# K projection of a cross-attention in three fp32r matmuls with a context split on GpSimd

**Profiler page.** How to read it: one execution, slowest core, us unless ns; L and a number is a source line. 1 busy time by engine, 2 the same in 40 slices (tenths; PEclk the granted TensorE clock), 3 DMA queues, 4 the chain that set the end, 5 groups by cost and what they waited for, 6 DMA issues and landing times.

```text
span 275.2 us, 8260 instructions
## 1 busy us (share of the span) xinstructions
PE 253.0 (92%) x3555; PEld 195.3 (71%) x3555; DVE 122.6 (45%) x348; ACT 174.4 (63%) x248; POOL 36.4 (13%) x70
## 2 busy tenths in 40 slices
PE   7897999984999989999998899998898899989996
PEld 2465866862568868668675567686898558979996
DVE  5795245411452213783432018566756315673122
ACT  5468787896178895767989788872443452405441
POOL 4511002230000030010110330101101251010000
PEclk9999999999599999999999999999799999999999
DMA  7379983799109930009979200000000000000000
GB/s 214 89 129 198 251 216 133 126 199 226 31 2 176 212 76 2 2 4 172 214 187 418 92 2 2 2 2 2 0 0 4 1 2 2 0 10 12 0 2 19
DMA packets 4941, 23.63 MB, mean 86 GB/s; under 512 B 1347, under 2 KB 2212, under 8 KB 2788
## 3 DMA queue, kind: packets, MB, share of 16 engines
q1 hardware_dynamic: 4500, 22.83, 34.5%
q10 hardware_dynamic: 402, 0.23, 0.3%
HBM read 9.17 MB, written 0.26 MB: 34 GB/s over the span
## 4 chain that ended last, share of the span: by engine, by line
PE 69%; issue 7%; DVE 6%; ACT 6%; SPq 5%; DMA 3%; POOL 2%; POOLq 0%; ACTq 0%; DVEq 0%
PE ps L1148 17%; PE ps L1134 12%; PE ps L1415 8%; PE ps L1075 6%; PE ps L1082 6%; SPq L379 5%; ACT probs L556 5%; PE ps L1321 3%; PE ps L1395 3%; PE ps L1396 2%; PE ps L1397 2%; DMA kx<-khi 2%; PE ps L1334 1%; PE ps L1362 1%; PE ps L1181 1%
## 5 line engine op out<-in xcount | busy, mean ns | idle before, releaser
L556 ACT ACTIVATE probs<-ps 128x1024 f32<-128x1024 f32 x108 | 104.4, 1027 | 26.2 <-PE ps L1134 26.2
L1148 PE MATMUL ps<-probs,vx 128*9 128x128 f32 x1728 | 58.2, 276 | 0.7 <-issue 0.7
L1134 PE MATMUL ps<-qx,kx 64*128 64x256 f32 x512 | 49.2, 309 | 5.1 <-ACT probs L556 4.1
L1148 PEld LDWEIGHTS ps<-probs,vx 128*9 128x9 f32 x1728 | 43.1, 91 | 13.5 <-issue 5.5
L1134 PEld LDWEIGHTS ps<-qx,kx 64*128 64x128 f32 x512 | 35.4, 188 | 20.1 <-ACT probs L556 9.3
L611 ACT ACTIVATE hid<-ps 128x256 f32<-128x256 f32 x64 | 22.9, 384 | 20.3 <-PE ps L1397 20.1
L1415 PE MATMUL ps<-w,hid 128*128 128x128 f32 x256 | 32.1, 277 | 0.1
L1415 PEld LDWEIGHTS ps<-w,hid 128*128 128x128 f32 x256 | 30.3, 192 | 1.5 <-issue 1.4
L556 ACT ACTIVATE probs_more<-ps 128x1024 f32<-128x1024 f32 x20 | 19.9, 1032 | 9.0 <-PE ps L1134 9.0
L1075 PE MATMUL ps<-ctxT,wkv 97*128 97x512 f32 x32 | 18.1, 658 | 5.6 <-DVE klo L686 4.3
L1395 PE MATMUL ps<-tThi,w1hi 128*128 128x256 f32 x64 | 20.4, 319 | 1.0 <-ACT hid L611 0.4
(11 more groups left out here) (225 smaller groups left out, 291.4 us busy)
## 6 DMA issues: line engine op xcount, KB each, us to landing
kx<-khi SPq DMA_DIRECT2D x32, 256.0 KB, 5.2
kx<-klo SPq DMA_DIRECT2D x16, 256.0 KB, 5.3
w<-in_w SPq DMA_DIRECT2D x2, 2048.0 KB, 11.3
ctxT<-in_ctx SPq DMA_DIRECT2D x3, 768.0 KB, 8.1
kx<-kx SPq DMA_DIRECT2D x1, 1024.0 KB, 9.3
wa<-in_wa SPq DMA_DIRECT2D x1, 960.0 KB, 9.1
ctxT<-in_ctx SPq DMA_DIRECT2D x2, 384.0 KB, 5.4
xb<-in_x SPq DMA_DIRECT2D x1, 256.0 KB, 3.2
```

Source lines behind the costliest of these rows:

```text
L556: nc.scalar.activation(probs_of(b, m).rearrange("p (a n) -> p a n", a=2), score_buf(b, m), ACT.Exp).then_inc(probs_ready, 1)
L1134: last = mm(ps[:, score_bank(b, m) + half, bass.ts(n, PT)], kx[rows, par, g, k:k + P], qx[rows, par, g, 0:PT], start=True, stop=True)
L1148: last = mm(ps[32 * i:32 * i + VW, PO[b], bass.ts(g, T)], vx[:, par, 2 * t + n, GH * g + i, :], probs_of(b, m)[:, bass.ts(i // 2 * 4 + 2 * ...
```

**Starting point.**

- median of 3 runs: 279.03 us (277.32 to 280.12)
- profiled execution, its own time: 277.26 us
- its span: 275.2 us
- TensorE, matmul busy: 253.0 us (92%)
- ScalarE busy: 174.4 us (63%)
- VectorE busy: 122.6 us (45%)
- GpSimd busy: 36.4 us (13%)
- chain that ended last: TensorE 69%, issue 7%, VectorE 6%, ScalarE 6%, SyncE's queue 5%, DMA 3%

**Reference program.**

```python
def _L0_xattn_ref(q, kv, Wq, bq, Wk, bk, Wv, bv, Wo, bo, scale):
    qh = (q @ Wq + bq).reshape(b, lq, H, HD).transpose(0, 2, 1, 3)      # q (4, 128, 128)
    kh = (kv @ Wk + bk).reshape(b, lkv, H, HD).transpose(0, 2, 1, 3)    # kv (4, 2048, 96)
    vh = (kv @ Wv + bv).reshape(b, lkv, H, HD).transpose(0, 2, 1, 3)
    scores = jnp.einsum('bhqd,bhkd->bhqk', qh, kh) * scale[0]
    attn = jax.nn.softmax(scores, axis=-1)
    out = jnp.einsum('bhqk,bhkd->bhqd', attn, vh)
    ...
    return out @ Wo + bo
x = x + _L0_xattn_ref(_layernorm(x, axis=-1), ctx_768, ...)
x = x + _L0_attn_ref(_layernorm(x, axis=-1), ...)
x = x + _L0_ffn_ref(_layernorm(x, axis=-1), ...)
```

**Patch.** Sequences two to four compute K as `wk_hi·ctx_hi + wk_lo·ctx_hi + wk_hi·ctx_lo`, three fp32r matmuls of 512 columns, in place of one fp32 matmul. GpSimd splits the weights once and each chunk of the context before its matmuls, into one pair of buffers, so that a split waits for the matmuls of the chunk before. The order of chunks of the third sequence goes from K first to two V chunks first. Sequence one keeps the fp32 matmul.

```diff
-K_ORDER = {1: "vvvkkkkv", 2: "kkkkvvvv", 3: "vvkkkkvv"}
+K_ORDER = {1: "vvvkkkkv", 2: "vvkkkkvv", 3: "vvkkkkvv"}
@@ placements
+        wk_hi = place("wk_hi", [P, D], F32R)
+        wk_lo = place("wk_lo", [P, D], F32R)
+        part = marks["w1hi"][0] + 12 * 1024
+        ctx_hi = place("ctx_hi", [P, CW], F32R, offset=part)
+        ctx_lo = place("ctx_lo", [P, CW], F32R, offset=part + marks["ctx_hi"][1])
@@ gpsimd, after the addition of bo (L468)
+            def split_ctx(b, c):
+
+                pool.wait_ge(k_proj, CH * b + c)
+                keys = ctxT[0:DC + 1, b % 2, c * CW:(c + 1) * CW]
+                link(pool.tensor_copy(ctx_hi[0:DC + 1, :], keys))
+                pool.tensor_tensor(ctx_lo[0:DC + 1, :], keys, ctx_hi[0:DC + 1, :].bitcast(F32),
+                                   ALU.subtract).then_inc(ctx_split, 1)
+
+            link(pool.tensor_copy(wk_hi[0:DC + 1, :], wkv[0:DC + 1, 0:D]))
+            pool.tensor_tensor(wk_lo[0:DC + 1, :], wkv[0:DC + 1, 0:D], wk_hi[0:DC + 1, :].bitcast(F32),
+                               ALU.subtract).then_inc(ctx_split, 1)
             pool.wait_ge(qx_ready, G)
             for b in range(1, B):
                 if b >= 2:
                     pool.wait_ge(scores_ready, NT * (b - 1))
                 for g in range(G):
                     q_group(pool, b, b % 2, g)
                     pool.wait_ge(qx_ready, G * b + g + 1)
+                pool.wait_ge(in_ctx[b % 2], (16, 16, 32, 32)[b])
+                for c in range(CH):
+                    split_ctx(b, c)
@@ tensor
+            def project_k_split(b, c, out):
+
+                pe.wait_ge(ctx_split, CH * (b - 1) + c + 2)
+                mm(bank(out), wk_hi[0:DC + 1, :], ctx_hi[0:DC + 1, :], start=True, stop=False)
+                mm(bank(out), wk_lo[0:DC + 1, :], ctx_hi[0:DC + 1, :], start=False, stop=False)
+                mm(bank(out), wk_hi[0:DC + 1, :], ctx_lo[0:DC + 1, :], start=False, stop=True).then_inc(k_proj, 1)
@@ chunk
                 elif order[c] == "k":
-                    project_k(b_next, par, done["k"], MISC[b_next])
+                    project_k_split(b_next, done["k"], MISC[b_next])
```

More of the change, by code:

```diff
@@ L162, in build @@
         ident_rows = place("ident_rows", [P, G, P], offset=marks["w1hi"][0] + marks["qs_rep"][1] + marks["wq_rows"][1])
+        wk_hi = place("wk_hi", [P, D], F32R)
[3 more added lines that the diff above has]
+        ctx_lo = place("ctx_lo", [P, CW], F32R, offset=part + marks["ctx_hi"][1])
+        assert part >= marks["ident_rows"][0] + marks["ident_rows"][1]
+        assert part + 2 * marks["ctx_hi"][1] <= marks["w1hi"][0] + marks["w1hi"][1]
         slab_end = at[0]
@@ L230, in build @@
         k_proj, k_hi, k_lo = sem("k_proj"), sem("k_hi"), sem("k_lo")
+        ctx_split = sem("ctx_split")
         v_proj, v_ready = sem("v_proj"), sem("v_ready")
```

**After the run.** The kernel now needs 3.4% more time.

| | before | after |
|---|---|---|
| median | 278.5 us (4 runs, 277.32 to 280.12) | 288.33 us (4 runs, 286.63 to 289.5) |
| profiled execution, span | 275.2 us | 285.8 us |
| TensorE, matmul busy | 253.0 us (92%) | 251.9 us (88%) |
| GpSimd busy | 36.4 us (13%) | 59.9 us (21%) |
| mean granted clock of TensorE | 0.981 | 0.958 |

The change is slower: ratio 1.0344, 95% interval 1.0266 to 1.0422. TensorE's busy time fell by 1.1 us while the span grew by 10.6 us, so the time was lost in waits.

The account below looks back on a forecast made before the run. The prediction took TensorE as the bound, heading the chain of waits with 69%. Its terms, +16.5 + 3 − 4.3 − 3 − 3 = +9.2 us, gave 288.2 us, between 284 and 293, with a 0.91 chance of slower.

Parts of the forecast that it names:

- the gain of the three matmuls: K chunks on TensorE: three fp32r matmuls take about 0.70 us against 1.12, 0.4 us less each, counted as 3 us.
- the standstill of TensorE at the first K chunk of sequence two: TensorE wants the first split at 36.5 us, gets it at 53.0 us and can do nothing else: 16.5 us lost.
- The first split of the context done at 53.0 us: GpSimd, in order: 46.25 + 1.28 (bo addition) + 0.7 (weights' split) + 2.7 (Q groups) + 2.1 (context split) = 53.0 us.
- Slow matmuls behind the standstill, 3 us: TensorE behind the wait for sequence two's first split: slow matmuls cost about 3 us more.
- V first in the third sequence: Before sequence three's second K chunk: the 4.32 us wait goes, and about 3 us of slow matmuls behind it.
- ScalarE's three exps, 3.1 us: Groups on ScalarE: three exps of 1.03 us hold each group to 3.1 us, cutting the matmuls' gain from 5 to 3.
- Later splits fit between chunks: GpSimd's splits after the first, about 2 us each, fit into the 2.3 us of scores and values between chunks.
- The strongest way to the other side: Late weights land before 37 us, GpSimd splits early, only gains stay: about 270 us; chance of faster 0.04.
- The reason given: Against an early split on GpSimd: no sign of it, since the late weights' landing depends on no K chunk.

**Why the prediction was right, and which term was off.**

The prediction, 288.2 us from a sum of +9.2 us, met the measured 288.33 us (+9.8 us, from 278.5). Its mechanism held. The term that failed is the gain of the three matmuls, counted at 0.4 us a chunk where the trace shows 0.17; the others came out within about 1 us, once a slow start of the profiled execution is allowed for. That the sum fits to 0.1 us is luck: the interval of the measured ratio leaves 7.4 to 11.8 us, and the spans of the two profiled executions differ by 10.6 us.

**The main cause is the standstill of TensorE at the first K chunk of sequence two.** GpSimd splits the context only after an addition that waits for weights of a later stage; that addition started at 47.22 us, GpSimd needed 6.7 us for addition, weight split, Q groups and first context split, and TensorE, which runs its instructions in order too, started the K chunk at 54.05 us instead of 36.49. It idled 13.96 us ahead of it, and not the 16.5 us of the prediction, because in this execution it also came to the chunk 3.6 us late, after a stretch at half the clock in sequence one that the change has no part in. With the addition alone moved behind those splits, and the rest of the change kept, the kernel took 271.03 us instead of 288.33; in ratios to the kernel before, 0.9658 instead of 1.0344. The difference of 0.0686 is 19.1 us of 278.5. The prediction had 16.5 us for the standstill and 3 us for the slow matmuls behind it, 19.5 together. The Trainium skill states it as a rule (PSUM — Partial Sum Buffer, "Engine vs sequencer instructions"): the queues of ScalarE, VectorE and GpSimd are strictly first in, first out. The trace agrees: GpSimd sat idle for 19.77 us up to 47.22 us with the split of the K weights behind that addition in its list, and TensorE had read these weights at 8.62 us.

**The first split of the context done at 53.0 us.** It was done at 53.9 us. The addition started 1.0 us later than in the trace before, and the steps took what the prediction took for them: the addition 1.26 us, the weights' split about 0.8, the four Q groups 2.69, the context split 0.61 and 1.26 us.

**Slow matmuls behind the standstill, 3 us.** The granted clock was 0.51 from 54.0 to 59.7 us, the lower of its two levels, 1.2 GHz. The values behind the first K chunk took 2.68 us on the chain of waits where the same step takes 1.43 at the full clock, the K chunk 1.62 instead of 0.89, the scores 1.47 instead of 0.91: 2.5 us in all.

**V first in the third sequence gives 7.3 us back.** It does. In the two traces the lag of the kernel after falls from 19.6 us to 12.5 us in the first two chunks of sequence three, 7.1 us. V first alone, on the kernel before, took 271.82 us against 280.11, 8.3 us less; put back to K first in the kernel with the addition moved, it cost 6.8 us (277.82 against 271.03). What it removes is TensorE's wait for VectorE, which may save the first K chunk only when the copies of the K before have landed, and the stretch at half the clock behind that wait. VectorE's wait for these copies in the kernel before (us in total, times, longest):

```profile
DVE khi L709 <- DMA kx<-khi: 7.4, 1, 7.4
```

**Three matmuls save 0.4 us a chunk, 3 us counted in all: too much.** The step that failed is the pace of three matmuls of 512 columns, taken as 0.70 us from matmuls that follow others of their own kind. The chain of waits of the kernel after shows them (start, length, what):

```profile
59.82 0.43 PE ps L1098
60.25 0.23 PE ps L1099
60.49 0.23 PE ps L1100
60.71 1.43 PE ps L1177 x48
```

The second and third take 0.23 us, but the first 0.43: 0.89 us in place of the 1.06 us of one fp32 matmul on the chain before, so 0.17 us a chunk and 2.0 us over twelve. That the chain books the surplus on the first is its way of counting: in the timeline the three start at 59.75, 60.09 and 60.33 us and the values behind them at 60.65, so it lies at both ends of the group. For an isolated matmul of 512 columns the Trainium skill gives (TensorE: Matmul & The Clock Gate, "Back-to-back issue gap") 518 cycles when warm, which is 216 ns, and for matmuls in a stream about 131 ns. The second and third of each chunk, at 0.23 us, lie near the first of these figures and far from the second. Why they cost something was not tried. ScalarE's three exps, 3.1 us, for which the prediction cut the gain from 5 to 3 us, did not hold the groups of sequence two: those with three matmuls start 3.23 us apart (59.75 and 62.98 us).

In whole times the gain shows once of two times. V first with three matmuls and the addition moved took 271.03 us, V first with the one fp32 matmul 271.82, with intervals of the two ratios that overlap almost wholly (0.9590 to 0.9726, and 0.9606 to 0.9760). With the third sequence K first, three matmuls and the addition moved took 277.82 us against 280.11 of the kernel before, with an interval of the ratio that leaves out 1 (0.9786 to 0.9956). The trace of the first of these four kernels has a loss that is larger than the gain, at the third K chunk of sequence two; its chain of waits there:

```profile
43.05 1.43 issue
44.48 0.38 PE ps L1164
44.86 0.43 PE ps L1099
45.29 0.40 PE ps L1100
45.69 0.43 PE ps L1101
46.12 2.65 PE ps L1178 x48
```

TensorE stood for 1.43 us in the middle of a group of scores, for nothing that the profile shows, and ran slow behind it: 1.43 + 1.22 for the values + 0.37 for K, 3.0 us. A pause at the same place is in three other traces, and shorter: 0.22 us in the kernel before, 0.20 us with V first alone, 0.64 us with three matmuls, the addition moved and K first, where the clock stayed at 1.00. The trace of the kernel after has none. What the pause waits for stays open. So the change's own subject, K in fp32r, is worth 0.8 us by the medians in the one pair, which is within the noise, and 2.3 us in the other (3.6 us by the ratio).

**Later splits fit between chunks.** They did: all but the first made TensorE wait 0.3 us in total in the kernel after. Each took 0.61 + 1.28 us, against 2.34 us of scores and values between two K chunks.

**The strongest way to the other side**, GpSimd reaching the split early, at about 270 us: the late weights did land late, so it did not come; with the addition moved, which lets the splits start early, the kernel took 271.03 us, so the price was right. The reason given, that this landing depends on no K chunk, is true of the chunks of sequence two only: in SyncE's queue the late weights stand behind the copies of sequence one's K, and in the trace of the kernel after, where these came late, the last of the late weights was issued at 38.63 us instead of 36.35.

**What to carry to other kernels.**

Before work is given to an engine that looks free, look at what its program waits for ahead of the new place: a share of 13% busy says nothing about when it gets there, the row of the last instruction ahead, with its releaser, does. When two parts of a change pull against each other (here the standstill and the order, about 19 and 7 us), price each at the place where it acts; the measured total alone, a slower kernel, would have hidden a gain of 7 to 8 us. A long wait on TensorE can cost more than itself: those of 3.5, 4.3 and 14.0 us among the K chunks here were each followed by about 6 us at half the clock, some 2.5 to 3 us on top.

**What the runs showed of the hardware that was not expected.**

The length of a short wait did not decide whether the clock was lost. In the kernel with the addition moved, TensorE was idle for 1.43 us, and the granted clock was down behind it. The stretches of that kernel (start, end and length; busy time and instructions of TensorE, its weight loads, VectorE, ScalarE and GpSimd; granted clock, DMA share and rate):

```profile
41.00:44.40 3.40, 2.06 (x55) 1.63 (x43) 1.74 (x3) 3.02 (x4) 1.69 (x2) 1.00 0.85 310
44.40:49.00 4.60, 4.52 (x56) 2.75 (x58) 1.98 (x3) 1.25 (x2) 2.73 (x3) 0.63 0.05 13
49.00:52.00 3.00, 3.00 (x65) 2.24 (x61) 1.36 (x3) 2.39 (x3) 0.38 (x1) 1.00 0.01 3
```

The mean of 0.63 over 4.6 us is a mixture of the two levels (0.50 from 45.5 to 48.5 us); TensorE had been busy at 1.00 before. In the kernel with the addition moved and the third sequence K first, an idle time of 1.42 us, behind a busy stretch at 1.00 too, left the clock at 1.00:

```profile
62.80 0.98 PE L1164 MATMUL ps<-qx,kx 64*128 64x256 f32 x12 [1.42 <-POOL qx L355]
62.80:64.00 1.20, 1.20 (x24) 1.07 (x28) 0.00 (x0) 0.60 (x1) 1.12 (x2) 1.00 0.88 314
```

And one wait for GpSimd at the start of the program, as long in both kernels, kept the clock in the kernel with the addition moved (first pair of lines) and lost it in the kernel after (second pair):

```profile
8.26 1.10 PE L1105 MATMUL ps<-ctxT,wkv 97*128 97x512 f32 x2 [2.48 <-POOL headsel L446]
9.20:12.00 2.80, 2.80 (x11) 1.57 (x10) 1.97 (x11) 1.62 (x3) 1.43 (x3) 1.00 0.11 26
```

```profile
8.62 2.04 PE L1104 MATMUL ps<-ctxT,wkv 97*128 97x512 f32 x2 [2.49 <-POOL headsel L446]
9.20:15.00 5.80, 5.80 (x11) 2.70 (x10) 3.19 (x16) 1.20 (x3) 3.63 (x14) 0.50 0.06 13
```

What decides between the two no run here shows. Nor did the loss grow with the wait: the matmuls at half the clock cost 1.6 us behind the wait of 1.43 us, 2.9 us behind that of 4.32 us in the kernel before, and 2.5 us behind that of 13.96 us in the kernel after.
